# Gate product 3 behind arguments 3, and the copies and turns of the carry in other places: a state-space layer with a quantised feed-forward on eight cores

## The chip, the cores and the metric

The kernel runs on the 8 cores of one Trainium2 chip, as one program on all of them. Each core takes 256 tokens of one of four sequences; no core waits for another inside the program. The metric is the time of the slowest core in device microseconds. Engines are named as the profile names them: PE is TensorE's matmul (PEld its weight load), DVE is VectorE, ACT is ScalarE, POOL is GpSimd, SP the engine that issues the DMAs.

## What is computed

A layer norm, a selective state-space layer, a second layer norm and a feed-forward product with 4-bit weights, each with a residual. The change lies in the state-space layer:

```python
proj = hidden_states @ W_in.T
x, gate = (proj[..., :D_IN], proj[..., D_IN:])          # D_IN = 1024
...                                                     # convolution of 4 taps
x = jax.nn.silu(xc)
ssm = x @ W_x.T                                         # R = 32, N = 16
ts, Bm, Cm = (ssm[..., :R], ssm[..., R:R + N], ssm[..., R + N:])
...
dt = jax.nn.softplus(ts @ W_dt.T + b_dt)
A = -jnp.exp(A_log.astype(jnp.float32))
def step(state, inp):
    dt_t, B_t, C_t, u_t = inp
    dA = jnp.exp(dt_t[..., None] * A)
    state = state * dA + (dt_t * u_t)[..., None] * B_t[:, None, :]
    y = jnp.einsum('bdn,bn->bd', state, C_t)
    return (state, y)
...
y = ys.transpose(1, 0, 2) + x * D
y = y * jax.nn.silu(gate)
return y @ W_out.T
```

## The kernel before

**Tiles.** The 1024 channels are 8 tiles d of 128. A core owns 256 tokens and needs, for the state at their start, the 256 tokens before them (its history).

**The history of a tile** is not scanned. Four units h = 4d to 4d + 3 (two blocks of 128 tokens, two halves each) go through this path: TensorE multiplies the summed time steps `tail_dt` with a diagonal of A (`arguments(h)`, L721, into PSUM), ScalarE takes the exponential (`exponentials(h)`, L1053), VectorE weights it with the turned gain `dtu_t` (`weighted(h)`, L1316; five of the later units are weighted by GpSimd, L1565), TensorE contracts the weights with B (`contract(d, tb)`, L737, two per tile), ScalarE copies the result (`copy_carry_t(d)`, L1072), TensorE turns it with one small product (`turn_carry(d)`, L745), ScalarE copies the turned carry (`copy_carry(d)`, L1078), and GpSimd adds it to the first column of the gains (`enter(s)`, L1573).

**The own tokens of a tile** are scanned in four groups s = 4d to 4d + 3 of four states each, 32 groups in all: ScalarE makes the decays in one of two PSUM buffers (`decays(s)`, L1064 and L1066), GpSimd the gains (L1557), VectorE scans (L1328) and multiplies with C (L1338), TensorE sums the four states (`sum_group(s)`, L760, eight records), VectorE multiplies the sum of a tile with its gate (L1323). All engines walk through the same loop over s, each in an order that is written out by hand and kept strictly; semaphores stand between the engines.

**Around the loop.** TensorE also makes the eight gate products (`gate(m)`, L649) and the products of the next tile's time steps (`dt_product(d)`, L657, which waits for `copy_carry(d - 2)` because both use PSUM bank 7). ScalarE turns these into softplus parts (L1014 to L1034), GpSimd sums them (L373 to L393), and VectorE makes the tail sums (L1306). The gain of a tile is turned by TensorE (`turn_gain(d)`, L697) and copied by ScalarE (`copy_turned(d)`, L1042). Gate product 3 lies in bank 6, where the turned gain of tile 1 goes next, so `turn_gain(1)` waits for `gate_raw(3)` (L985), the copy of the gate product.

The Silu of the gates runs twice on ScalarE, on four tiles each, in groups 2 and 18 (`silu_gates`, L1082 to L1085), between two loads of a table set.

**Which waits matter for the change.** `arguments(3)` waits for the weighting of unit 1, since both units use one PSUM buffer; `contract(0, 1)` waits for `copy_turned(1)`; `copy_carry_t(d)` waits for the contractions of its tile; `turn_carry(d)` waits for that copy; `arguments(4)` waits for the tail sum of tile 1.

```python
elif m == 3:
    pe.wait_ge(first_soft, RELU_O)
...
elif d == 1:
    pe.wait_ge(g_raw, 4)
...
if tb == 1 or d >= 1:
    pe.wait_ge(tdtu_done, min(d + 2, DT))
```

Of the kernel before, what the change touches and what calls it, by code (L numbers as in the profile page):

```python
# [117 lines left out]
def build(nc, x, live_in, w_in, conv_w, conv_b, w_x, w_dt, a_log, d_skip, group_mean, w_out,  # L118
# [42 lines left out]
    LATE_GATES, GATE_TILES = 4, range(3, 7)  # L161
# [12 lines left out]
    with ExitStack() as ctx:  # L174
# [290 lines left out]
        with nc.Block() as block:  # L465
# [129 lines left out]
            def _(pe):  # L595
# [200 lines left out]
                turn_gain(0)  # L796
                arguments(1)
                arguments(2)
                gate(3)
                arguments(3)  # L800
                contract(0, 0)
                turn_gain(1)
                contract(0, 1)
                arguments(4)
                turn_carry(0)
                arguments(5)
                dt_product(2)
                for s in range(1, GROUPS + 1):
                    if s == CATCH_UP:
                        arguments(EARLY_EXP)  # L810
                        gate(LATE_GATES)
                    for h in UNITS_AT.get(s, ()):
                        if h != EARLY_EXP:
                            arguments(h)
                    for d in at_slot(s, 1):
                        if d == 1:
                            turn_carry(d)
                    for d in at_slot(s, 2):
                        if d > 1:
                            contract(d, 0)  # L820
                            contract(d, 1)
                    if 0 <= s - 1 < GROUPS:
                        sum_group(s - 1)
                    for d in at_slot(s, 2):
                        if d > 1:
                            turn_carry(d)
                    if s == 2:
                        turn_gain(2)
                    for d in at_slot(s, LEAD_TURN):
                        if d >= 3:  # L830
                            turn_gain(d)
                    for d in at_slot(s, LEAD_DT - 1):
                        if d in GATE_TILES[1:]:
                            gate(d + 1)
                    for d in at_slot(s, 2):
                        if d == 1:
                            contract(d, 0)
                            contract(d, 1)
                    for d in at_slot(s, LEAD_DT):
                        dt_product(d)  # L840
                    for d in OUT_SLOTS.get(s, ()):
                        out_product(d)
# [92 lines left out]
            def _(act):  # L935
# [174 lines left out]
                act.wait_ge(dt_done, 1)  # L1110
                act.activation(ln_one[:, :], less_one[:, :], ACT.Ln, bias=one[:, 0:1]).then_inc(soft_done, LN - EXP)
                exponentials(2)
                gate_raw(3)
                exponentials(3)
                copy_turned(1)
                decays(0)
                exponentials(4)
                copy_carry_t(0)
                copy_carry(0)
                skip_diagonal(0)  # L1120
                for s in range(GROUPS):
                    for d in at_slot(s, 1):
# [31 lines left out]
                    for d in at_slot(s, LEAD_TURN):  # L1154
                        if d >= 3:
                            copy_turned(d)
                    if s in SILU_SLOTS:
                        first = LATE_GATES * SILU_SLOTS.index(s)
                        silu_gates(first, first + LATE_GATES)
                    for d in at_slot(s, 2):  # L1160
                        if d:
                            skip_diagonal(d)
                            if d < DT - 1:
                                copy_carry_t(d)
                    for d in at_slot(s, LEAD_DT):
                        if d >= 3:
                            softplus_parts(d)
# [525 lines left out]
```

## Time and profile before

| what | value |
|---|---|
| time, median of 3 runs | 311.87 us (309.76 to 312.44) |
| the profiled execution | 310.61 us |
| its span, slowest core (core 0) | 308.8 us |
| spans of the cores | 304.3 to 308.8 us |
| busy, PE / DVE / ACT / POOL | 274.0 / 252.4 / 198.5 / 223.0 us |
| granted PE clock, mean of core 0 | 0.950 |
| DVE scan L1328, 32 times | 73.2 us, 2289 ns each |
| ACT exponentials L1053 into PSUM, 27 times | 27.3 us, 1012 ns each; 13.9 us idle before them |

The scans run from about 72 to 232 us of core 0's span; before lie the norm, the input products and the convolution, behind it the feed-forward product, in which PE is busy nearly all of the time. Busy times are averages over stages with different limits, so the rows below are read stage by stage: an engine's timeline gives start, duration, engine, line, operation, count and, in brackets, how long the engine was idle before and what released it. The granted clock is 1.00 at 2.4 GHz and 0.50 at 1.2 GHz.

### The profile page before, as it was taken

Reading aid. Unit: us, or ns where it says so; the run is one execution under the profiler, and the core shown is the slowest. Engines: PE = TensorE matmul, PEld = TensorE weight load, DVE = VectorE, ACT = ScalarE, POOL = GpSimd, SP = SyncE. Lnnn points to the kernel's source line nnn. Section 1 sums busy time; section 2 is a strip of 40 time slices with the busy share of each in tenths; the row PEclk is TensorE's granted clock in tenths of the full one; section 3 lists DMA queues with packets and bytes.
Section 4 is the critical chain, followed back from the end, with each engine's and each line's share of the span. In section 5 each row is a group of like instructions: output and inputs, shape, how many; then the busy total and the mean of one; then the engine's idle time right before and its main releaser. Section 6 shows DMA issues by size and latency. Waiting matters only on the chain.

```text
span 308.8 us, 4885 instructions; the slowest of 8 cores (304.3 to 308.8 us)
## 1 busy us (share of the span) xinstructions
PE 274.0 (89%) x1631; PEld 187.0 (61%) x1631; DVE 252.4 (82%) x301; ACT 198.5 (64%) x409; POOL 223.0 (72%) x213
## 2 busy tenths in 40 slices
PE   6899999983978799998998689989999789999994
PEld 2477755441554465665765346656555579999993
DVE  4696887756969898999999739999989799998832
ACT  3786667555898778878798768758724445444421
POOL 2598571276695798999999759997613679999740
PEclk9999999587599999999999687999999999999999
DMA  6853212797000000000000000005005345444001
GB/s 169 257 168 106 77 29 91 279 270 270 0 2 0 0 3 0 2 1 0 2 2 2 0 0 2 0 2 136 11 25 168 110 138 143 134 145 122 30 0 68
DMA packets 12321, 22.88 MB, mean 74 GB/s; under 512 B 2413, under 2 KB 3925, under 8 KB 12168
## 3 DMA queue, kind: packets, MB, share of 16 engines
q1 hardware_dynamic: 12296, 22.57, 24.3%
q8 instruction: 13, 0.21, 0.3%
q14 instruction: 12, 0.10, 0.1%
HBM read 21.60 MB, written 0.96 MB: 73 GB/s over the span
## 4 chain that ended last, share of the span: by engine, by line
PE 37%; POOL 22%; issue 15%; DVE 13%; ACT 8%; DMA 2%; SPq 1%; POOLq 0%; DVEq 0%; ACTq 0%
POOL gain L1557 9%; PE bank L51 7%; PE bank L53 7%; PE bank L52 7%; PE bank L721 5%; DVE bank L1328 4%; POOL e_hist L1565 3%; PE bank L760 3%; PE bank L649 2%; ACT bank L1066 2%; PE bank L792 2%; DMA gi<-g_idx 2%; POOL dt L383 2%; DVE e_hist L1316 2%; POOL a_diag L1511 1%
## 5 line engine op out<-in xcount | busy, mean ns | idle before, releaser
L1328 DVE TENSOR_TENSOR_SCAN bank<-bank,gain 128x1024 f32<-128x1024 f32 x32 | 73.2, 2289 | 6.5 <-POOL gain L1573 3.9
L1557 POOL TENSOR_TENSOR gain<-dtu_o,bb 128x1024 f32<-128x1024 f32 x32 | 75.4, 2362 | 2.3 <-DVE bank L1328 2.1
L760 PE MATMUL bank<-prod,ident 128*128 128x256 f32 x244 | 65.3, 413 | 1.0 <-POOL prod L1608 0.9
L760 PEld LDWEIGHTS bank<-prod,ident 128*128 128x128 f32 x244 | 47.9, 203 | 21.6 <-issue 8.8
L1066 ACT ACTIVATE bank<-dt,a_neg 128x255 f32<-128x255 f32 x128 | 53.0, 464 | 0.0
L721 PE MATMUL bank<-a_diag,tail_dt 32*128 32x512 f32 x128 | 38.8, 717 | 9.7 <-DVE e_hist L1316 9.2
L1316 DVE TENSOR_TENSOR e_hist<-bank,dtu_t 128x1024 f32<-128x1024 f32 x27 | 32.7, 1214 | 16.0 <-ACT bank L1053 16.0
L1338 DVE TENSOR_TENSOR prod<-bank,cc 128x1024 f32<-128x1024 f32 x32 | 38.9, 1215 | 1.1
L1053 ACT ACTIVATE bank<-bank 128x1024 f32<-128x1024 f32 x27 | 27.3, 1012 | 13.9 <-PE bank L721 13.9
L1621 POOL TENSOR_TENSOR wg_lo<-q,wg_hi 128x512 fp32r<-128x512 f32 (+1 forms) x14 | 17.4, 1252 | 10.9 <-ACT wg_hi L1178 10.8
L51 PE MATMUL bank<-xt_hi,wg_hi 128*128 128x256 f32 (+1 forms) x88 | 24.9, 283 | 0.0
L53 PE MATMUL bank<-xt_hi,wg_lo 128*128 128x256 f32 (+1 forms) x88 | 24.8, 282 | 0.0
L52 PE MATMUL bank<-xt_lo,wg_hi 128*128 128x256 f32 (+1 forms) x88 | 24.8, 282 | 0.0
L721 PEld LDWEIGHTS bank<-a_diag,tail_dt 32*128 32x128 f32 x128 | 10.5, 204 | 21.0 <-issue 20.1
L1256 DVE SCALAR_TENSOR_TENSOR xc<-bank,cw,xc 128x509 f32<-128x509 f32 (+2 forms) x24 | 18.0, 748 | 5.6 <-ACT xc L978 4.8
L373 POOL TENSOR_TENSOR dt<-dt,expo 128x512 f32<-128x512 f32 x7 | 8.9, 1269 | 16.9 <-ACT expo L1021 16.9
L649 PE MATMUL bank<-xt_own,wraw 128*128 128x256 f32 x64 | 18.3, 435 | 0.0
L737 PEld LDWEIGHTS bank<-e_hist,b_pad 128*32 128x32 f32 x512 | 13.4, 110 | 7.5 <-issue 4.1
L737 PE MATMUL bank<-e_hist,b_pad 128*32 128x128 f32 x512 | 15.9, 274 | 2.0 <-ACT dtu_t L1042 1.0
L51 PEld LDWEIGHTS bank<-xt_hi,wg_hi 128*128 128x128 f32 (+1 forms) x88 | 16.5, 188 | 1.3 <-issue 0.7
L1178 ACT ACTIVATE wg_hi<-q 128x512 fp32r<-128x512 f32 (+1 forms) x14 | 8.3, 593 | 13.8 <-DVE q L1434 13.8
L52 PEld LDWEIGHTS bank<-xt_lo,wg_hi 128*128 128x128 f32 (+1 forms) x88 | 16.5, 188 | 0.8
(206 smaller groups left out, 611.4 us busy)
## 6 DMA issues: line engine op xcount, KB each, us to landing
wraw<-w_in SPq DMA_DIRECT2D x16, 256.0 KB, 3.8
q<-qw_gu SPq DMA_DIRECT2D x12, 256.0 KB, 4.1
bb<-bc_scratch SPq DMA_DIRECT2D x4, 512.0 KB, 5.5
cc<-bc_scratch SPq DMA_DIRECT2D x4, 512.0 KB, 11.6
wo<-w_out SPq DMA_DIRECT2D x1, 2048.0 KB, 19.1
q_late<-qw_gu SPq DMA_DIRECT2D x8, 256.0 KB, 3.2
q_late<-qw_d SPq DMA_DIRECT2D x6, 256.0 KB, 4.2
x_raw<-x SPq DMA_DIRECT2D x4, 256.0 KB, 5.7
```

The costliest lines, as they stand in the source:

```text
L51: pe.matmul(out, hi_l, hi_r, start=start, stop=False, **kw)
L52: pe.matmul(out, hi_l, lo_r, start=False, stop=False, **kw)
L53: return pe.matmul(out, lo_l, hi_r, start=False, stop=stop, **kw)
L721: last = pe.matmul(args_of(h)[:, 512 * i:512 * (i + 1)], tail_dt[r, d % 2, P * tb:P * (tb + 1)], a_diag[r, d].rearrange("p n x -> p (n x)" ...
L737: last = pe.matmul(carry_tp[BLK * c:BLK * (c + 1), :], b_pad[:, tb, n, :], e_hist[(HB * d + tb) % RE][:, :, n, :], start=(tb == 0 and j == 0),
L760: last = pe.matmul(yp, ident[:, :], prod[:, s % RP, n, :], start=False, stop=(g4 == NG4 - 1 and n == count - 1))
L1053: act.activation(made, source, ACT.Exp).then_inc(exp_done, 1)
L1066: done = act.activation(by_state[:, n, 1:], dt[:, d % 3, HIST + 1:], ACT.Exp, scale=a_neg[:, d, 4 * g4 + n:4 * g4 + n + 1])
L1316: dve.tensor_tensor(product, args_of(h).rearrange("p (r n x) -> p r n x", r=2, n=NS), by_block, ALU.mult).then_inc(weighted_done, 1)
L1328: dve.tensor_tensor_scan(state[s % 2], state[s % 2], gain[:, s % RG].rearrange("p n t -> p (n t)"), 0.0, ALU.mult, ALU.add).then_inc(h_don ...
L1338: dve.tensor_tensor(prod[:, s % RP].rearrange("p n t -> p (n t)"), state[s % 2], cc[:, 4 * g4:4 * g4 + 4, :].rearrange("p n t -> p (n t)") ...
L1557: pool.tensor_tensor(gain[:, s % RG], dtu_o[:, d % 2:d % 2 + 1, :].broadcast_to([P, 4, OWN]), bb[:, 4 * g4:4 * g4 + 4, :], ALU.mult).then_ ...
```

## The change

Only the order in which TensorE and ScalarE issue their work is changed; no instruction is added or taken away, and VectorE, GpSimd and the DMAs keep their order.

```diff
@@ TensorE
                 arguments(2)
+                arguments(3)
                 gate(3)
-                arguments(3)
                 contract(0, 0)
                 turn_gain(1)
                 contract(0, 1)
+                turn_carry(0)
                 arguments(4)
-                turn_carry(0)
                 arguments(5)
...
-                    for d in at_slot(s, 1):
-                        if d == 1:
-                            turn_carry(d)
...
                     for d in at_slot(s, 2):
                         if d > 1:
                             turn_carry(d)
+                    for d in at_slot(s, 1):
+                        if d == 1:
+                            turn_carry(d)
@@ ScalarE
                 exponentials(2)
+                exponentials(3)
                 gate_raw(3)
-                exponentials(3)
                 copy_turned(1)
                 decays(0)
-                exponentials(4)
                 copy_carry_t(0)
                 copy_carry(0)
+                exponentials(4)
                 skip_diagonal(0)
...
-                    if s in SILU_SLOTS:
-                        first = LATE_GATES * SILU_SLOTS.index(s)
-                        silu_gates(first, first + LATE_GATES)
+                    if s == SILU_SLOTS[0]:
+                        silu_gates(0, LATE_GATES)
                     for d in at_slot(s, 2):
                         if d:
-                            skip_diagonal(d)
                             if d < DT - 1:
                                 copy_carry_t(d)
+                            skip_diagonal(d)
+                    if s == SILU_SLOTS[1]:
+                        silu_gates(LATE_GATES, 2 * LATE_GATES)
```

The start of the loop on TensorE, before the first scan, in the program's order; a line with - stands there before, with + after the change (L649 is gate product 3, L721 the arguments, two products for each unit, L737 the two contractions, L697 the turn of gain 1, L745 turn 0):

```order
 L721 MATMUL bank_3<-a_diag,tail_dt 128x512 x2
+L721 MATMUL bank_5<-a_diag,tail_dt 128x512 x2
 L649 MATMUL bank<-xt_own,wraw 128x256 x4
-L721 MATMUL bank_5<-a_diag,tail_dt 128x512 x2
 L737 MATMUL bank<-e_hist_60,b_pad 32x128 x16
 L697 MATMUL bank<-ident,dtu_h 128x128 x2
 L737 MATMUL bank<-e_hist_61,b_pad 32x128 x16
+L745 MATMUL bank<-pick_carry,carry_t 128x16
 L721 MATMUL bank_3<-a_diag,tail_dt 128x512 x2
-L745 MATMUL bank<-pick_carry,carry_t 128x16
 L721 MATMUL bank_5<-a_diag,tail_dt 128x512 x2
```

The gate product has moved from ahead of arguments 3 to between them and the first contraction, and turn 0 from behind arguments 4 to behind the second contraction.

The second Silu on ScalarE, in group 18, as it stands before the change, from the decays of group 19 on (L1005 is the skip diagonal, L1072 the copy carry_t, L1078 the copy of the turned carry):

```order
L1066 ACTIVATE bank_3<-dt,a_neg 128x255 x4
L1082 ACT_TABLE_LOAD
L1084 ACTIVATE g<-g 128x1024
L1085 ACT_TABLE_LOAD
L1005 ACTIVATE d_diag<-ident,dsk_sb 128x128
L1072 ACTIVATE carry_t<-bank 128x128
L1078 ACTIVATE carry<-bank 128x16
```

And after it:

```order
L1066 ACTIVATE bank_3<-dt,a_neg 128x255 x4
L1072 ACTIVATE carry_t<-bank 128x128
L1005 ACTIVATE d_diag<-ident,dsk_sb 128x128
L1082 ACT_TABLE_LOAD
L1084 ACTIVATE g<-g 128x1024
L1085 ACT_TABLE_LOAD
L1078 ACTIVATE carry<-bank 128x16
```

The copy carry_t and the diagonal, in this order, have moved ahead of the first table load; the copy of the turned carry stays behind the second.

Group 3 on TensorE (L760 is sum 2, L745 turn 1, L657 the product of the time steps of tile 3):

```order
 L721 MATMUL bank_5<-a_diag,tail_dt 128x512 x2
-L745 MATMUL bank<-pick_carry,carry_t 128x16
-L760 MATMUL bank<-prod,ident 128x256 x4
+L760 MATMUL bank<-prod,ident 128x256 x4
+L745 MATMUL bank<-pick_carry,carry_t 128x16
 L657 MATMUL bank<-ts,wd 128x512
```

Turn 1 has moved behind the sum.

## Rows read from the trace of the kernel before

**Rows 1.** The cores: span in us and mean granted clock.
```profile
core 0: 308.8 us, clock 0.950
...
core 2: 308.6 us, clock 0.945
```

**Rows 2.** Chain of waits, core 0: start us, us, what.
```profile
59.77 3.70 PE bank L649 x8
...
168.46 1.28 ACT L1082
...
172.12 0.40 ACT d_diag L1005
```

**Rows 3.** Timeline, core 0, VectorE: start, duration, operation, [idle before, releaser].
```profile
97.97 1.23 DVE L1316 TENSOR_TENSOR e_hist<-bank,dtu_t 128x1024 f32<-128x1024 f32 x1 [0.40 <-ACT bank L1053]
...
175.25 2.30 DVE L1328 TENSOR_TENSOR_SCAN bank<-bank,gain 128x1024 f32<-128x1024 f32 x1 [1.69 <-ACT bank L1066]
182.88 1.23 DVE L1316 TENSOR_TENSOR e_hist<-bank,dtu_t 128x1024 f32<-128x1024 f32 x1 [5.33 <-ACT bank L1053]
...
231.93 0.42 DVE L1323 TENSOR_TENSOR yg<-bank,g 128x256 f32<-128x256 f32 x1 [1.29 <-PE bank L760]
```

**Rows 4.** Timeline, core 0, ScalarE, groups 18 to 20.
```profile
166.78 1.66 ACT L1066 ACTIVATE bank<-dt,a_neg 128x255 f32<-128x255 f32 x4
...
172.43 0.26 ACT L1072 ACTIVATE carry_t<-bank 128x128 f32<-128x128 f32 x1
...
175.40 1.02 ACT L1053 ACTIVATE e_hist<-bank 128x1024 f32<-128x1024 f32 x1 [0.19 <-PE bank L721]
180.33 0.60 ACT L1014 ACTIVATE expo<-bank 128x512 f32<-128x512 f32 x1 [3.90 <-PE bank L657]
```

**Rows 5.** Timeline, core 0, TensorE, groups 18 and 19.
```profile
167.54 1.99 PE L760 MATMUL bank<-prod,ident 128*128 128x256 f32 x8
172.74 0.61 PE L745 MATMUL bank<-pick_carry,carry_t 128*128 128x16 f32 x2 [3.20 <-ACT carry_t L1072]
173.28 2.08 PE L721 MATMUL bank<-a_diag,tail_dt 32*128 32x512 f32 x4
175.29 3.78 PE L760 MATMUL bank<-prod,ident 128*128 128x256 f32 x8
```

**Rows 6.** Timeline, core 0, GpSimd, groups 19 and 20.
```profile
174.77 0.20 POOL L1573 TENSOR_TENSOR gain<-gain,carry 128x4 f32<-128x4 f32 x1
176.51 2.34 POOL L1565 TENSOR_TENSOR e_hist<-e_hist,dtu_t 128x1024 f32<-128x1024 f32 x1 [1.54 <-ACT e_hist L1053]
182.01 1.27 POOL L373 TENSOR_TENSOR dt<-dt,expo 128x512 f32<-128x512 f32 x1 [3.16 <-ACT expo L1021]
```

**Rows 7.** Timeline, core 2, TensorE, start of the loop.
```profile
58.28 1.99 PE L649 MATMUL bank<-xt_own,wraw 128*128 128x256 f32 x8
61.48 1.13 PE L721 MATMUL bank<-a_diag,tail_dt 32*128 32x512 f32 x4 [1.21 <-DVE e_hist L1316]
...
64.96 1.08 PE L737 MATMUL bank<-e_hist,b_pad 128*32 128x128 f32 x32 [0.98 <-DVE e_hist L1316]
...
68.39 0.40 PE L745 MATMUL bank<-pick_carry,carry_t 128*128 128x16 f32 x2 [1.29 <-ACT carry_t L1072]
```

**Rows 8.** Timeline, core 2, ScalarE, start of the loop.
```profile
64.02 0.39 ACT L1042 ACTIVATE dtu_t<-bank 128x256 f32<-128x256 f32 x1 [0.37 <-PE bank L697]
...
67.15 1.01 ACT L1053 ACTIVATE bank<-bank 128x1024 f32<-128x1024 f32 x1 [1.09 <-PE bank L721]
68.07 0.27 ACT L1072 ACTIVATE carry_t<-bank 128x128 f32<-128x128 f32 x1
```

**Rows 9.** Stretches, busy us, then PEclk; core 2's first, then core 0's.
```profile
58.20:61.40 3.20, 2.07 (x12) 1.44 (x8) 2.69 (x3) 2.73 (x5) 0.28 (x1) 1.00 1.05 376
...
53.30:63.30 10.00, 10.00 (x27) 4.74 (x25) 7.47 (x16) 5.87 (x10) 3.63 (x5) 0.50 0.77 254
172.80:179.00 6.20, 6.20 (x14) 3.47 (x15) 3.06 (x2) 2.85 (x7) 4.51 (x3) 0.50 0.00 0
```

## The prediction

> **What bounds the kernel now.** I read the cores first, then the chain of waits on the slowest one, then its timelines engine by engine, then the start of the loop on a core that is at full clock there. Core 0 sets the time with 308.8 us [rows 1]; the profiled execution took 310.6 us, so 1.8 us lie around the span, and it stands 1.3 us under the median of the runs shown (311.87).
>
> From the first scan on, VectorE takes its work strictly in program order and is nearly always busy, so the time that it idles there is time lost, unless a later wait takes it back. The longest two idle times stand together: 1.69 us before scan 20 and 5.33 us before the weighting of unit 26 [rows 3]. From there to the end of the loop it idles only once more (1.29 us for the last sum [rows 3]), so what is won before reaches the end. The chain of waits runs through the same place [rows 2]: the second Silu with its two table loads starts at 168.46, the skip diagonal at 172.12, and only behind these comes the copy carry_t, at 172.43 [rows 4]. TensorE has nothing to do from 169.53 until that copy (3.20 us), and afterwards runs at half clock: its arguments take 2.08 us, a sum 3.78 where the one before took 1.99 [rows 5, 9].
>
> The other place is the start of the loop. Scan 0 waits for the first carry, which comes after the turn L745. Core 0 was at half clock there from 53.3 to 63.3 us [rows 9] and its gate product 3 took 3.70 us [rows 2]; core 2, second slowest with 308.6 us [rows 1] and at full clock over this place, took 1.99 us for the same product [rows 7].
>
> **The change at the second Silu (group 18).** The copy of tile 5 moves from behind Silu and diagonal to just behind the decays, which end at 166.78 + 1.66 = 168.44 [rows 4]. From there, on core 0:
> - TensorE ends sum 17 at 169.53 and finds carry_t ready; the turn ends at about 169.9, the arguments of unit 25 at 171.0 (1.13 at full clock [rows 7]), sum 18 at 173.0 (1.99), against 173.3, 175.3 and 179.0 before [rows 5].
> - ScalarE does copy and diagonal (0.3 us each), then the Silu block, which took 172.12 - 168.46 = 3.66 us [rows 2], now 169.1 to 172.75. It then has the copy of the carry (to 172.9), decays 1.66 (to 174.6) and the exponential of unit 25, 1.02 us from 174.6, before from 175.40 [rows 4].
> - Product 7 of the time steps (L657) waits for the copied carry and for sum 18, so it runs from 173.0 to 174.1. The three softplus passes then follow the exponential at once, at 175.6 instead of 180.33, where ScalarE had waited 3.90 us [rows 4].
> - VectorE's weighting of unit 26 started 182.88 - 180.33 = 2.55 us after the first of these passes; now 178.15, which is 4.7 us earlier. GpSimd weights unit 25 from 175.7 to 178.0 (2.34 us) and goes on to the softplus sum at 178.0 instead of 182.01 [rows 6], 4.0 earlier. Scan 20 gains only 0.2, since its carry is entered by GpSimd at 174.77 after work that does not move [rows 6].
> - What is late next: the last softplus parts on GpSimd, for which VectorE's tail sum of tile 7 waits. The place is worth the smaller number: **4.0 us**. Bounds: 4.7 if GpSimd catches up, 3.4 if the clock falls in the thin stretch between product 7 and the arguments of unit 26, so that these take 2.08 instead of 1.13 us.
>
> The Silu starts 0.6 us later for it, which costs nothing: its result is wanted only by the gate of tile 4, past 180 us. The Trainium skill, "ScalarE: Activation LUTs", What ACT_TABLE_LOAD costs, puts a switch of table sets at about 2.66 us with its drain. The two switches and the Silu together took 3.66 us here, so the trace does not agree. With the page's figure the block would be an estimated 6.4 us and the gain 1.3.
>
> The other swaps of copy and diagonal (groups 2, 6, 10, 14, 22) bring the copy 0.3 us earlier. Where a sum product still stands ahead of the turn this is hidden behind it; without that cover it would be worth those 0.3 us at most.
>
> **Group 3.** Turn 1 moves behind sum 2, whose product is ready. The sum thus runs while TensorE would wait for carry_t. The copied carry comes 0.3 us later, which scan 4 has room for, since VectorE reaches it late. The following product, the softplus passes and the exponential of unit 9 come 0.4 us earlier, and VectorE waited exactly 0.40 us for that exponential [rows 3]: **0.4 us**, with nothing and 0.4 as bounds.
>
> **The start of the loop.** By core 2's rows, with the clock as it was: arguments 3 wait for the weighting of unit 1 and cannot start before 61.48. Until now gate product 3 lay in that wait (58.28 to 60.27, so only 1.21 us were idle) [rows 7]. Now TensorE idles from about 58.35, where the arguments ahead of it end, to 61.48, and the gate product runs behind arguments 3 (1.13), from 62.55 to 64.55. Queued behind it are the contraction (1.08) and the turn of gain 1 (0.4, by what lies between the contraction's end and 64.02), which needs the bank that the gate result is copied out of. So dtu_t is copied at 65.97 instead of 64.02 [rows 8]. The second contraction waits for that copy: 66.4 instead of 64.96 [rows 7]. The decays (1.66) stand behind it on ScalarE and end at 68.0. Against this, carry_t no longer waits for the exponential of unit 4 (67.15 to 68.16): it is copied at 67.9 instead of 68.07 [rows 8], and turn 0 follows at 68.2 instead of 68.39 [rows 7]. **The gain is 0.2 us.** The exponentials of units 4 and 5, now later, are covered by scan 0 (2.30 us, as in [rows 3]).
>
> That holds if the clock stays. From 58.2 to 61.4 it was 1.00 on core 2 [rows 9], with the gate product in 2 of the 3.2 us. With the product gone this stretch is empty, about as long as the wait of 3.20 us on core 0, behind which the clock stood at half (1.2 of 2.4 GHz) [rows 5, 9]. I therefore take it that the clock falls here. The arguments then take 2.08 us (61.5 to 63.55), the gate product up to 3.70 (to 67.2), the contraction ends at 68.25, the turn at 68.65, the dtu_t copy at 69.1, the decays at 70.75, carry_t at 71.0, and turn 0 starts at 71.1: **2.7 us later** than 68.39. Bounds: 1.5 if the fall comes late or the clock returns inside the gate product, 3.7 if contraction and turn are slow as well. Core 0 was at half clock already. It loses by the wait alone: the gate product ends 4 us later than before, the earlier arguments and the earlier carry give most of it back, and I put it at 1.3, between 0.3 and 2.3 us.
>
> The Trainium skill, "TensorE: Matmul & The Clock Gate", Loop structure matters more than you think, asks for matmuls back to back, since a burst that follows a long wait starts at the slow clock. It speaks against taking the gate product out of the wait. The fall after 169.53 agrees with it; no row shows this wait empty. By the rule the time is that of the forecast, without it that of the first rival.
>
> **Sum.** A core at full clock at the start: -4.0 - 0.4 + 2.7 = -1.7 us. Core 2 comes to 308.6 - 1.7 = 306.9. Core 0 comes to 308.8 - 4.4 + 1.3 = 305.7. The slowest is then at 306.9, the time 306.9 + 1.8 = **308.7 us**, 1.9 us (0.6%) under the profiled execution.
>
> **Rivals.**
> 1. The clock survives the empty wait. For it: it was 1.00 on core 2 although TensorE idled for 1.21 us of that stretch. Against it: the fall after 3.20 us. Core 0, with its own early fall, then sets the time: 308.8 - 4.4 + 0.3 + 1.8 = 306.5 us.
> 2. The other side: the clock falls in the wait and does not return until the first sums. Both contractions then take up to 2 x 1.08 us, so that the first ends at 69.4, the dtu_t copy at 70.5, the second contraction at 72.7, and turn 0 starts at 73.1, 4.7 us late; the arguments of units 4 and 5, now behind it, take 2.08 us each, and VectorE waits about another 0.8 us for unit 5: 5.5 us in all. For it: on core 0 the clock stayed down for 10 us at this place [rows 9]. Against it: it came back there as the gate product ended, at 63.3 us [rows 2, 9]. It decides as soon as the loss passes 4.4 us; core 2 comes to 309.7, the time to 311.5 us, slower than before.
> 3. The second place gives back half, because VectorE and GpSimd meet a wait behind 183 us that the trace of before hides: 2 us less, 310.7 us. Nothing in the rows speaks for it, since VectorE is busy through from 182.88.
>
> **How the numbers follow.** Forecast 0.50, rival 1 0.32, rival 2 0.10, rival 3 0.05, the rest 0.03. The forecast's own bounds (1.5 to 3.7, 3.4 to 4.7) give 306.8 to 310.3. The range runs from rival 1 with the higher gain, 305.8, to rival 2, 311.5. A measurement of this kernel tells about 1% from no change. Rival 1 is 1.3% faster, and of the forecast about a seventh lies beyond 1%: faster 0.37. Slower by over 1% needs rival 2 together with more: 0.06. Within 1%: 0.57.
>
> **What would show it.** Second place: TensorE's wait before turn 5 gone, sum 18 at 1.99 us, VectorE's 5.33 us before unit 26 shrunk to under 1.5. Group 3: the 0.40 us gone. Start: the wait before arguments 3 at 3.1 us instead of 1.21, the granted clock at 0.50 and gate product 3 nearer 3.7 than 2 us, scan 0 two to three us later on the cores that were at full clock. The prediction is wrong if the clock stays at 1.00 in that stretch, or if another wait of VectorE's between 183 and 232 us grows by what was won.

## The result, and the profile after

| what | before | changed |
|---|---|---|
| time, median of 8 runs each | 311.18 us (309.76 to 312.44) | 308.13 us (307.52 to 309.42) |
| ratio of the two, 95% interval | | 0.9906 (0.9877 to 0.9934) |
| the profiled execution | 310.61 us | 308.99 us |
| span of the slowest core | 308.8 us (core 0) | 307.2 us (core 1) |
| mean span of the eight cores | 306.7 us | 305.4 us |
| busy, PE / DVE / ACT / POOL | 274.0 / 252.4 / 198.5 / 223.0 us | 273.1 / 252.9 / 198.0 / 222.8 us |

The change is faster by 0.9%, with an interval that lies between 0.7 and 1.2%. The time of 308.13 us is 0.6 under the 308.7 that was forecast. The program has a second, slower state in some of its executions, with a lower granted clock on some cores, and all medians here and below are of executions outside it. The engines are as busy as before; what changed is where they wait. The cores of the changed kernel, span in us and mean granted clock (core 0 and core 2 answer to [rows 1]):

```profile
core 0: 305.1 us, clock 0.955
core 1: 307.2 us, clock 0.944
core 2: 303.7 us, clock 0.961
```

To see where the time went, I measured six stretches of each core's timelines. The table gives the mean over the cores (first row of before: cores 1 to 7, since core 0 was at half clock there):

| stretch | before | changed | difference |
|---|---|---|---|
| TensorE, start of arguments 3 to start of turn 0 | 6.91 | 8.65 | +1.74 |
| VectorE, start of scan 0 to scan 4 | 22.44 | 23.11 | +0.67 |
| scan 4 to scan 8 | 22.40 | 22.09 | -0.31 |
| scan 8 to scan 20 | 58.45 | 58.27 | -0.18 |
| scan 20 to scan 31 | 50.48 | 47.02 | -3.46 |
| scan 31 to the end | 83.07 | 83.04 | -0.03 |

So the second Silu's place gained, the start of the loop lost, and in between little happened on the mean. Below, a fall means that a core's granted clock goes from 1.00 to 0.50.

**The second Silu's place.** Timeline of TensorE, core 0, changed kernel (start, duration, operation, [idle before, releaser]), against [rows 5]:

```profile
167.44 1.99 PE L760 MATMUL bank<-prod,ident 128*128 128x256 f32 x8
169.27 0.29 PE L745 MATMUL bank<-pick_carry,carry_t 128*128 128x16 f32 x2
169.49 1.13 PE L721 MATMUL bank<-a_diag,tail_dt 32*128 32x512 f32 x4
170.55 1.99 PE L760 MATMUL bank<-prod,ident 128*128 128x256 f32 x8
172.75 1.12 PE L657 MATMUL bank<-ts,wd 33*128 33x512 f32 x2 [0.20 <-ACT carry L1078]
175.42 1.57 PE L721 MATMUL bank<-a_diag,tail_dt 32*128 32x512 f32 x4 [1.56 <-ACT e_hist L1053]
176.93 3.19 PE L760 MATMUL bank<-prod,ident 128*128 128x256 f32 x8
```

The turn follows the sum at once: the wait of 3.20 us is gone, and arguments and sum 18 run at full clock (1.13 and 1.99 us). But there is a new wait, 1.56 us before arguments 26, and behind it the clock is at half again: the arguments take 1.57 and sum 19 takes 3.19 us.

ScalarE, GpSimd and VectorE of the same core at that place, against [rows 4, 6, 3]:

```profile
168.27 0.26 ACT L1072 ACTIVATE carry_t<-bank 128x128 f32<-128x128 f32 x1
...
168.84 1.28 ACT L1082 ACT_TABLE_LOAD   x1
...
172.51 0.18 ACT L1078 ACTIVATE carry<-bank 128x16 f32<-128x16 f32 x1
...
175.18 0.58 ACT L1014 ACTIVATE expo<-bank 128x512 f32<-128x512 f32 x1
```

```profile
174.68 0.20 POOL L1574 TENSOR_TENSOR gain<-gain,carry 128x4 f32<-128x4 f32 x1
175.36 2.35 POOL L1566 TENSOR_TENSOR e_hist<-e_hist,dtu_t 128x1024 f32<-128x1024 f32 x1 [0.48 <-ACT e_hist L1053]
177.67 1.26 POOL L373 TENSOR_TENSOR dt<-dt,expo 128x512 f32<-128x512 f32 x1
```

```profile
97.24 1.21 DVE L1317 TENSOR_TENSOR e_hist<-bank,dtu_t 128x1024 f32<-128x1024 f32 x1
...
174.97 2.30 DVE L1329 TENSOR_TENSOR_SCAN bank<-bank,gain 128x1024 f32<-128x1024 f32 x1 [1.51 <-POOL gain L1574]
178.08 1.23 DVE L1317 TENSOR_TENSOR e_hist<-bank,dtu_t 128x1024 f32<-128x1024 f32 x1 [0.80 <-ACT bank L1053]
...
183.28 0.69 DVE L1307 TENSOR_TENSOR_SCAN tail_dt<-one,dt 128x256 f32<-128x256 f32 x1 [0.31 <-POOL dt L386]
...
197.06 1.23 DVE L1317 TENSOR_TENSOR e_hist<-bank,dtu_t 128x1024 f32<-128x1024 f32 x1 [0.54 <-ACT bank L1053]
...
228.20 0.42 DVE L1324 TENSOR_TENSOR yg<-bank,g 128x256 f32<-128x256 f32 x1 [1.29 <-PE bank L760]
```

Core 0 starts sum 17 at 167.44 us, where it was 167.54 before, so the times at this place can be set side by side. VectorE's 5.33 us before unit 26 have become 0.80. From scan 20 to the last sum it was 231.93 - 175.25 = 56.68 us [rows 3] and is 228.20 - 174.97 = 53.23. The first line shows unit 9 (97.24) with no wait ahead of it, where there were 0.40 us.

**The start of the loop.** TensorE, core 2, against [rows 7]; then the granted clock of core 2 in stretches (busy us of each engine, then PEclk), against [rows 9]:

```profile
60.38 1.13 PE L721 MATMUL bank<-a_diag,tail_dt 32*128 32x512 f32 x4 [3.16 <-DVE e_hist L1317]
61.44 3.30 PE L649 MATMUL bank<-xt_own,wraw 128*128 128x256 f32 x8
64.67 1.41 PE L737 MATMUL bank<-e_hist,b_pad 128*32 128x128 f32 x32
...
67.01 1.08 PE L737 MATMUL bank<-e_hist,b_pad 128*32 128x128 f32 x32 [0.57 <-ACT dtu_t L1042]
68.76 0.40 PE L745 MATMUL bank<-pick_carry,carry_t 128*128 128x16 f32 x2 [0.67 <-ACT carry_t L1072]
```

```profile
57.20:60.40 3.20, 0.04 (x6) 0.05 (x2) 3.04 (x5) 2.71 (x5) 1.11 (x2) 1.00 0.90 335
...
62.10:65.30 3.20, 3.20 (x19) 2.16 (x21) 1.83 (x3) 0.84 (x2) 2.91 (x4) 0.50 0.97 268
...
72.30:82.30 10.00, 7.43 (x16) 4.23 (x18) 10.00 (x8) 8.22 (x18) 7.31 (x8) 0.50 0.36 135
...
103.00:106.20 3.20, 3.20 (x8) 2.58 (x9) 2.36 (x3) 2.97 (x7) 3.06 (x5) 0.50 0.00 0
```

The wait before arguments 3 is 3.16 us and almost empty (TensorE 0.04 us busy in it). The clock is still 1.00 in the wait and through arguments 3, and stands at half just behind, so the gate product takes 3.30 us instead of 1.99. From arguments 3 to turn 0 it is 8.38 us; on cores 1 and 7, where arguments 3 are slow as well, it is 9.48 and 9.41. VectorE shows the loss: 5.77 us before scan 0 where it was 4.30 on core 2.

### The profile page after: what moved, and what is told of

It reads as the page before. It is cut to its first block, busy times and chain, and to the rows that moved or that the text cites. A ratio compares the mean times of both kernels' runs of the same rounds, so it can differ in the third digit from the quotient of the medians.

```text
span 307.2 us, 4885 instructions; the slowest of 8 cores (303.7 to 307.2 us)
## 1 busy us (share of the span) xinstructions
PE 273.1 (89%) x1631; PEld 188.8 (61%) x1631; DVE 252.9 (82%) x301; ACT 198.0 (64%) x409; POOL 222.8 (73%) x213
## 4 chain that ended last, share of the span: by engine, by line
PE 43%; DVE 17%; POOL 15%; issue 13%; ACT 8%; DMA 3%; SPq 0%; POOLq 0%; DVEq 0%; ACTq 0%
PE bank L51 8%; PE bank L53 8%; PE bank L52 8%; POOL gain L1558 6%; PE bank L760 5%; DVE bank L1329 5%; PE bank L721 4%; PE bank L737 3%; DMA x_raw<-x 3%; POOL e_hist L1566 2%; ACT bank L1066 2%; DVE e_hist L1317 2%; PE bank L792 2%; POOL dt L383 1%; DVE prod L1339 1%
## 5 line engine op out<-in xcount | busy, mean ns | idle before, releaser
L760 PE MATMUL bank<-prod,ident 128*128 128x256 f32 x244 | 64.0, 407 | 1.0 <-POOL prod L1609 0.9
L760 PEld LDWEIGHTS bank<-prod,ident 128*128 128x128 f32 x244 | 47.5, 202 | 22.2 <-issue 8.7
L721 PE MATMUL bank<-a_diag,tail_dt 32*128 32x512 f32 x128 | 36.6, 681 | 13.0 <-DVE e_hist L1317 11.4
L721 PEld LDWEIGHTS bank<-a_diag,tail_dt 32*128 32x128 f32 x128 | 10.0, 194 | 23.8 <-issue 23.2
L737 PEld LDWEIGHTS bank<-e_hist,b_pad 128*32 128x32 f32 x512 | 14.7, 117 | 7.2 <-issue 5.6
L737 PE MATMUL bank<-e_hist,b_pad 128*32 128x128 f32 x512 | 17.5, 292 | 1.6 <-ACT dtu_t L1042 1.6
L649 PE MATMUL bank<-xt_own,wraw 128*128 128x256 f32 x64 | 17.3, 418 | 0.0
```

The lines of the kernel that those rows point to most:

```text
L721: last = pe.matmul(args_of(h)[:, 512 * i:512 * (i + 1)], tail_dt[r, d % 2, P * tb:P * (tb + 1)], a_diag[r, d].rearrange("p n x -> p (n x)" ...
L737: last = pe.matmul(carry_tp[BLK * c:BLK * (c + 1), :], b_pad[:, tb, n, :], e_hist[(HB * d + tb) % RE][:, :, n, :], start=(tb == 0 and j == 0),
L760: last = pe.matmul(yp, ident[:, :], prod[:, s % RP, n, :], start=False, stop=(g4 == NG4 - 1 and n == count - 1))
```

## The experiments

All ran beside the kernel before. Experiments 1 to 4 share a median of 311.05 us for it (15 runs), experiments 5 to 8 one of 311.0 us (11 runs). Stretches and cores are those of one profiled execution of each kernel.

### 1. The second Silu's place alone

```diff
-                    if s in SILU_SLOTS:
-                        first = LATE_GATES * SILU_SLOTS.index(s)
-                        silu_gates(first, first + LATE_GATES)
+                    if s == SILU_SLOTS[0]:
+                        silu_gates(0, LATE_GATES)
                     for d in at_slot(s, 2):
                         if d:
-                            skip_diagonal(d)
                             if d < DT - 1:
                                 copy_carry_t(d)
+                            skip_diagonal(d)
+                    if s == SILU_SLOTS[1]:
+                        silu_gates(LATE_GATES, 2 * LATE_GATES)
```

> The kernel before with the ScalarE pieces in the loop alone: carry_t copied ahead of the skip diagonal in every slot, and the second Silu behind both. Mine: TensorE's wait of 3.2 us before turn 5 is gone, VectorE's 5.33 us before unit 26 falls to about 0.8, the stretch from scan 20 to the last sum is 3.4 us shorter (53.3 instead of 56.7 us, as in the changed kernel), and the start of the loop is as it was, with 4.3 us idle before scan 0 on cores at full clock: time 311.2 - 3.6 = 307.6 us, so 0.4 us or more under the changed kernel. Rival, that the stretch got shorter only because the clock fell at other times there than before: scan 20 to the last sum stays above 55 us here, time 310 us or more.

Measured: 305.02 us (304.79 to 305.77), ratio 0.9814 (0.9786 to 0.9841). Scan 20 to scan 31 takes 47.06 us (mean), as in the changed kernel, so the place itself gives what it gave there, whatever is done to the start. But the time fell by 6.0 us, not by 3.6: this one piece is 3.1 us faster than the whole change. The other 2.4 us were unexplained; experiment 7 is about them.

### 2. The start alone

```diff
-                gate(3)
                 arguments(3)
+                gate(3)
...
+                turn_carry(0)
                 arguments(4)
-                turn_carry(0)
```

(and exponentials, copies of ScalarE accordingly, as in the change)

> The kernel before with the start of the loop alone: gate product 3 behind arguments 3, turn 0 ahead of arguments 4. Mine: the wait before arguments 3 is 3.1 us on every core, the granted clock falls in it or just behind it, from the start of arguments 3 to turn 0 it is 8.4 us or more (6.91 on core 2 of the kernel before), VectorE idles 5.8 us before scan 0 where it was 4.30, and the time is 1 to 2 us over the kernel before, 312.2 to 313.2 us. Rival, that the start is neutral or a gain (the change's own purpose): 6.7 us from arguments 3 to turn 0, idle before scan 0 at 4.2, time 311 us.

Measured: 312.11 us, ratio 1.0037 (1.0012 to 1.0062). The wait before arguments 3 is 3.13 to 3.16 us on all cores, and arguments 3 to turn 0 takes 8.37 to 8.39 us on five cores and 9.39 to 10.01 on three. The start does cost. Its price in time, 1.1 us, is below that of its stretches.

### 3. Gate product 3 back in the wait

The changed kernel with

```diff
                 arguments(2)
-                arguments(3)
                 gate(3)
+                arguments(3)
```

(and the copy and the exponential of ScalarE accordingly)

> The changed kernel with the one piece undone: gate product 3 stands ahead of arguments 3 again, in the wait, and turn 0 stays ahead of arguments 4. Mine: the clock stays at full over the wait; carry_t, no longer behind the exponential of unit 4, is copied when the decays end, about 2 us after the second contraction starts; turn 0 then stands 4.9 us behind arguments 3 (8.4 in the changed kernel, 6.91 before); GpSimd's first gain (ends at 67.65 on core 2 before) ends last, so VectorE idles about 2.4 us before scan 0 instead of 5.77. That is 3.3 us off the changed kernel: 304.8 us (303.7 to 305.8), under both kernels. Rival, that the later arguments 4 and 5 take the gain back: VectorE waits 1 us or more for unit 4 or 5 behind scan 0, time 306.5 us or more.

Measured: 304.49 us, ratio 0.9796 (0.977 to 0.9823); 3.6 us under the changed kernel. TensorE and VectorE of core 2:

```profile
58.61 1.99 PE L649 MATMUL bank<-xt_own,wraw 128*128 128x256 f32 x8
61.82 1.13 PE L721 MATMUL bank<-a_diag,tail_dt 32*128 32x512 f32 x4 [1.21 <-DVE e_hist L1317]
...
66.78 0.40 PE L745 MATMUL bank<-pick_carry,carry_t 128*128 128x16 f32 x2 [0.40 <-ACT carry_t L1072]
```

```profile
68.38 2.30 DVE L1329 TENSOR_TENSOR_SCAN bank<-bank,gain 128x1024 f32<-128x1024 f32 x1 [2.53 <-POOL gain L1574]
```

From arguments 3 to turn 0 it is 4.96 or 4.97 us on all eight cores, and VectorE idles 2.53 us before scan 0. The two pieces of the start are opposites: turn 0 ahead of arguments 4 brings 6.91 - 4.96 = 1.95 us on this stretch, gate product 3 behind arguments 3 takes this and more away.

### 4. The gate product twice

The changed kernel with

```diff
                 arguments(2)
+                gate(3, False)
                 arguments(3)
                 gate(3)
```

(`False` leaves out the semaphore count behind the first of the two products)

> The changed kernel with gate product 3 computed twice, once in the wait before arguments 3, with no count, and again behind arguments 3: the wait is filled, the order behind it is that of the change. Mine, if the clock is what costs: no fall to half there, the second product takes 1.99 us, 6.7 us from arguments 3 to turn 0 and 4.1 us idle before scan 0, so 1.6 us under the changed kernel on cores that lost one stretch and 2.6 on those that lost two: 306.3 us. Rival, that it is the order (the product ahead of the contraction) and not the clock: 8 us or more from arguments 3 to turn 0, VectorE's idle before scan 0 stays at 5.8 us, time 308 us.

Measured: 306.23 us, ratio 0.9859 (0.9818 to 0.9901); the profiled execution, of 309.25 us, is the slowest of the six. TensorE of core 1 and of core 0:

```profile
59.91 1.99 PE L649 MATMUL bank<-xt_own,wraw 128*128 128x256 f32 x8
63.12 1.13 PE L722 MATMUL bank<-a_diag,tail_dt 32*128 32x512 f32 x4 [1.21 <-DVE e_hist L1319]
64.17 1.99 PE L649 MATMUL bank<-xt_own,wraw 128*128 128x256 f32 x8
...
69.87 0.40 PE L746 MATMUL bank<-pick_carry,carry_t 128*128 128x16 f32 x2 [0.67 <-ACT carry_t L1074]
```

```profile
59.70 1.13 PE L722 MATMUL bank<-a_diag,tail_dt 32*128 32x512 f32 x4 [1.24 <-DVE e_hist L1319]
60.76 3.35 PE L649 MATMUL bank<-xt_own,wraw 128*128 128x256 f32 x8
...
68.07 0.40 PE L746 MATMUL bank<-pick_carry,carry_t 128*128 128x16 f32 x2 [0.67 <-ACT carry_t L1074]
```

On five cores the second product runs in 1.99 us and arguments 3 to turn 0 takes 6.75 us, as expected if the clock is what costs. On three cores (0, 3, 5) the clock fell there all the same, and it is 8.37 to 8.44 us. So gate product 3 behind arguments 3 costs 6.75 - 4.96 = 1.79 us by its order (it stands ahead of the first contraction), and another 8.38 - 6.75 = 1.63 us where the clock falls. So the emptied wait is one cause of the fall, but not the only one: why the clock fell on three cores although the wait was filled stays open.

### 5 and 6. Turn 1 behind sum 2, without it and with it

Experiment 5 is experiment 1 with turn 0 ahead of arguments 4 added; it is also experiment 3 without turn 1 behind sum 2. Experiment 6 is experiment 1 with only turn 1 behind sum 2 added:

```diff
-                    for d in at_slot(s, 1):
-                        if d == 1:
-                            turn_carry(d)
...
                     for d in at_slot(s, 2):
                         if d > 1:
                             turn_carry(d)
+                    for d in at_slot(s, 1):
+                        if d == 1:
+                            turn_carry(d)
```

> The second Silu's place of the first experiment with turn 0 ahead of arguments 4, and nothing else: the changed kernel without gate product 3 behind arguments 3 and without turn 1 behind sum 2. Beside the third experiment it tells what turn 1 behind sum 2 does. Mine now: that piece costs, because TensorE comes 0.4 us earlier into the wait before arguments 11, which grows from 0.98 to 1.40 us, and the clock falls at about 103 us on nearly every core; without it scans 4 to 8 take 21.2 us instead of 21.6 and no core shows that fall: 304.2 us, 0.5 under the third experiment. Rival, that the piece is the gain of 0.4 us that the prediction gives it: 305.1 us, above the third experiment.

> The second Silu's place of the first experiment with turn 1 behind sum 2, and nothing else. Mine now: the wait before arguments 11 is 1.40 us instead of 0.98, the clock falls at about 103 us on most cores, scans 4 to 8 take 21.6 us instead of 21.2, and the time is 305.5 us, 0.4 over the first experiment. Rival, the prediction's: VectorE's 0.4 us before unit 9 are gone and stay won: scans 4 to 8 at 20.9 us, 304.7 us.

Measured: experiment 5 takes 304.13 us, ratio 0.9775 (0.9742 to 0.9807); experiment 6 takes 305.45 us, ratio 0.9819 (0.979 to 0.9847). So with the piece the time is 0.4 us longer in both pairs (304.49 - 304.13 and 305.45 - 305.02). The intervals overlap in both, so a cost is likely but not shown; the gain of 0.4 us did not come in either. TensorE of the changed kernel (core 2), then of experiment 5 (core 1), behind sum 3 (arguments 10, arguments 11, sum 4; the expectations call the first of them arguments 11):

```profile
97.09 1.13 PE L721 MATMUL bank<-a_diag,tail_dt 32*128 32x512 f32 x4 [1.40 <-DVE e_hist L1317]
...
101.87 1.13 PE L721 MATMUL bank<-a_diag,tail_dt 32*128 32x512 f32 x4 [1.73 <-DVE e_hist L1317]
...
103.94 3.08 PE L760 MATMUL bank<-prod,ident 128*128 128x256 f32 x8
```

```profile
92.69 1.13 PE L721 MATMUL bank<-a_diag,tail_dt 32*128 32x512 f32 x4 [0.98 <-DVE e_hist L1317]
...
97.48 1.13 PE L721 MATMUL bank<-a_diag,tail_dt 32*128 32x512 f32 x4 [1.73 <-DVE e_hist L1317]
...
99.07 1.89 PE L760 MATMUL bank<-prod,ident 128*128 128x256 f32 x8
```

With the piece TensorE is early at arguments 10, which wait for VectorE in either case: 1.40 us instead of 0.98. The wait before arguments 11 is 1.73 us in both. About there the clock falls. Cores with half clock somewhere between 93 and 110 us: changed kernel 8 of 8, experiment 3 also 8, experiment 6 has 6; without the piece, experiment 5 has 4, where none was expected, and experiment 1 has 1. Not every fall there costs: on five cores of experiment 6 scans 4 to 8 take 20.97 to 21.03 us against 21.20 in experiment 1, so there the piece is worth 0.2 us. On the other three they take 21.66, 23.45 and 23.47. All eight cores of experiment 6 wait 1.40 us before arguments 10, so the longer wait is not enough by itself for a fall that costs.

### 7. Group 18 alone

The kernel before with copy and diagonal exchanged in group 18 and the second Silu behind them; in the other slots the diagonal stays first (the lines of the Silu are those of experiment 1):

```diff
...
-                            skip_diagonal(d)
+                            if s != SILU_SLOTS[1]:
+                                skip_diagonal(d)
                             if d < DT - 1:
                                 copy_carry_t(d)
+                            if s == SILU_SLOTS[1]:
+                                skip_diagonal(d)
```

> The kernel before with copy and diagonal ahead of the second Silu in group 18 alone; in the slots of the other tiles the diagonal stays ahead of the copy. The first experiment won 6.1 us where 3.4 lie behind scan 20. Mine: the rest comes from the other slots, above all that of tile 1, where TensorE's wait before turn 1 is 1.15 us with the diagonal first and 0.86 with the copy first, so that in the kernel before the clock falls on some cores at about 90 and 103 us (2.3 us between scans 4 and 8 each time) and in the first experiment on hardly any. Here such cores are back, and the time is 307.5 us. Rival, that the other slots bring their 0.3 us and no more: 305.4 us.

Measured: 306.95 us, ratio 0.9864 (0.9827 to 0.9901), 1.9 us above experiment 1; the two intervals overlap slightly. TensorE at turn 1, experiment 7 and then experiment 1, core 2 of each:

```profile
88.74 0.40 PE L745 MATMUL bank<-pick_carry,carry_t 128*128 128x16 f32 x2 [1.14 <-ACT carry_t L1072]
88.99 3.33 PE L760 MATMUL bank<-prod,ident 128*128 128x256 f32 x8
```

```profile
87.47 0.39 PE L745 MATMUL bank<-pick_carry,carry_t 128*128 128x16 f32 x2 [0.86 <-ACT carry_t L1072]
87.71 1.97 PE L760 MATMUL bank<-prod,ident 128*128 128x256 f32 x8
```

Where the copy stands 0.28 us earlier, the clock holds at turn 1. In experiment 7 six of eight cores fall to half between 88 and 102 us, and their scans 4 to 8 take 23.78 to 24.42 us; the other two, without the fall, take 21.48 and 21.49. In experiment 1 no core falls at that place, and it is 21.19 or 21.20 on seven. In the kernel before, cores 1, 2 and 7 had this fall (23.78 to 24.21 us). The longer wait makes the fall likelier and does not decide it: with 1.14 or 1.15 us before turn 1 the clock falls there on ten cores of 24 (six here, three in the kernel before, one in experiment 2), with 0.85 or 0.86 us on none of 16 (experiments 1 and 5). Group 18 by itself is thus worth 4.1 us, and the exchange in the slot of tile 1 most of the other 2: scans 8 to 20 and 20 to 31 are the same in experiments 7 and 1 within 0.1 us.

### 8. The wait behind product 2 filled

Experiment 3 with seven products of the identity with the own tokens ahead of the product of tile 2's time steps:

```diff
                         pe.wait_ge(carry_done, d - 1)
+                    if d == 2:
+                        for k in range(7):
+                            pe.matmul(dtp[d][:, 0:OWN], ident[:, :], xt_own[:, k % KH, :], start=True, stop=True)
                     pe.matmul(dtp[d]...
```

> The third experiment with seven products of the identity with the own tokens (3.3 us of TensorE's time) put ahead of the time-step product of tile 2, into the 3.8 us for which TensorE waits there before arguments 6; what they write is overwritten by that product. Mine: the half-clock stretch of 10 us from about 70 us on is gone or begins later than 76, the first sum takes 1.9 us instead of 3.6 and arguments 6 1.13 instead of 2.08, scans 0 to 4 take 21.5 us instead of 23.2: 303.0 us. Rival, that the fall comes from the work of the convolution's end before 68 us or that the loop is bound by VectorE there anyway: scans 0 to 4 above 22.8 us, 304.7 us.

Measured: 304.97 us, ratio 0.9803 (0.9776 to 0.9831): nothing gained on experiment 3 (304.49). Stretches of core 6 (busy us, PEclk):

```profile
70.00:80.00 10.00, 7.66 (x29) 4.21 (x28) 9.84 (x8) 9.44 (x21) 7.45 (x7) 1.00 0.62 249
82.30:85.30 3.00, 3.00 (x48) 2.18 (x40) 2.61 (x2) 2.96 (x5) 3.00 (x4) 0.52 0.02 5
```

The half-clock stretch from 70 us on is gone on all eight cores, so the wait behind product 2 is its cause. But six cores fall at 81 to 84 us instead, in the next place where TensorE has little to do (it waits there for the turned gain of tile 2), and scans 0 to 4 take 23.15 to 24.81 us on them. On the two without that fall, 0 and 1, it is 21.89. My number missed because I had not asked where the clock would fall next. No filling of that wait was tried.

| kernel | time | mean: scans 0 to 4 | 4 to 8 | 20 to 31 |
|---|---|---|---|---|
| before | 311.05 | 22.44 | 22.40 | 50.48 |
| changed | 308.13 | 23.11 | 22.09 | 47.02 |
| 1, Silu's place | 305.02 | 22.42 | 21.28 | 47.06 |
| 2, start | 312.11 | 22.96 | 22.14 | 50.41 |
| 3, gate product back | 304.49 | 23.16 | 21.86 | 47.03 |
| 4, gate product twice | 306.23 | 22.59 | 21.45 | 47.33 |
| 5, place and turn 0 | 304.13 | 22.73 | 21.73 | 46.95 |
| 6, place and turn 1 | 305.45 | 22.45 | 21.69 | 47.07 |
| 7, group 18 | 306.95 | 22.21 | 23.35 | 47.13 |
| 8, filled | 304.97 | 23.25 | 21.66 | 47.07 |

Experiment 5 has the lowest median, 304.13 us, 6.9 us under the kernel before and 4 under the changed one; the intervals of experiments 1, 3, 6 and 8 overlap with its own.

The pieces do not add up. Experiment 1 gives -6.0 us, experiment 2 gives +1.1, and turn 1 behind sum 2 gives +0.4 (experiment 6 against 1); the sum is -4.5, and the whole change is -3.05. Of the 1.5 us between them the stretches place 0.7 between scans 4 and 8: there the pieces, each against its own kernel without it, make -1.1 - 0.3 + 0.4 = -1.0 us, and the whole makes -0.3. The rest was not found.

## Why the prediction was right or wrong

**The time** came out 0.6 us below the forecast and inside the range. The two large terms, the second Silu's place and the start, were found in the trace with their mechanisms; the term of group 3 and the one of the other swaps failed. That the number is so near is luck in part: the forecast lay 1.9 us under the profiled execution, the median fell by 3.05, and the forecast names core 2 as the slowest with 306.9 us, while core 2 came to 303.7 and core 1 set the time with 307.2.

**The second Silu's place: mechanism right, size a little high.** The steps came almost to the time named for them: product 7 at 172.75 (said 173.0), the first softplus pass at 175.18 (175.6), GpSimd's softplus sum at 177.67 (178.0), unit 26 at 178.08 (178.15), VectorE's wait 0.80 (under 1.5), scan 20 0.28 us earlier (0.2). The term was 4.0 us with 3.4 as bound if the clock falls behind product 7. It fell there ahead of the end of arguments 26 on six cores, and scan 20 to scan 31 gained 3.46 us on the mean. The cores split: 46.49 us on cores 4 and 6, which run arguments 26 in 1.13 us, and 47.14 to 47.28 on the other six. The larger gain is 50.48 - 46.49 = 4.0. So the condition of the bound was the likelier case. Its size does not follow from its own rows: 4.0 - (2.08 - 1.13) is 3.05, and the arguments took 1.57 us and not 2.08. Cores 4 and 6 are also the two whose scans 4 to 8 take 23.55 and 23.46 us, against 21.62 to 21.65 on the others, so they had lost more there than they win here. Why the two go together stays open.

**The other swaps: wrong.** "Without that cover it would be worth those 0.3 us at most" is the sentence that failed. In the slot of tile 1 the turn had no sum ahead of it, so the 0.28 us shortened a wait of TensorE's behind which the clock fell on some cores of the kernel before. Experiment 7 against 1 puts the swaps at 1.9 us. This comes from a change in the clock, which the prediction did not consider for this piece. In the changed kernel turn 1 stands behind sum 2 anyway, so there the fall at about 90 us is avoided twice over.

**Group 3: the gain did not come.** The 0.40 us before unit 9 did go, as named, but they came back. TensorE waits 1.40 instead of 0.98 us before arguments 10, the clock falls soon after, and VectorE's wait before unit 12 is 1.24 us on core 0, where it was 0.67. Instead of -0.4 the time with the piece is 0.4 us longer in both pairs of experiments 5 and 6, within their noise; on cores without a costly fall 0.2 us of the gain stay. I had priced the time won by the wait that it removes and not asked which wait it lengthens.

**The start: mechanism right, size high, and it has a second part.** The wait before arguments 3 is 3.16 us (said 3.1), and the clock falls, as forecast against rival 1. It falls later than I took it: arguments 3 still take 1.13 to 1.16 us on four cores, and the contractions are mostly at full clock again. So turn 0 is 1.47 us late on six cores and about 2.5 on two, where the term was 2.7 with 1.5 as lower bound. The term of core 0 (+1.3, for a core that is at half clock there already) met no case: in the changed kernel core 0 was at full clock over the wait. The sum without the clock was -0.2 us, and experiment 4 shows 6.75 - 6.91 = -0.16. That small number hid two large ones, +1.79 for the gate product's place and -1.95 for turn 0's; costed apart, they would have shown that turn 0's half is the one to keep. Its 1.95 us are a gain at this place and not in the time: experiment 5 is 0.9 us under experiment 1, with intervals that overlap, since scans 0 to 8 get longer (22.73 + 21.73 against 22.42 + 21.28 us).

What the step left out is behind scan 0. TensorE, core 2, product 2 and arguments 6, before and then changed:

```profile
69.79 2.07 PE L657 MATMUL bank<-ts,wd 33*128 33x512 f32 x2
...
74.50 2.07 PE L721 MATMUL bank<-a_diag,tail_dt 32*128 32x512 f32 x4 [2.64 <-DVE e_hist L1316]
```

```profile
70.16 1.12 PE L657 MATMUL bank<-ts,wd 33*128 33x512 f32 x2
...
74.87 2.08 PE L721 MATMUL bank<-a_diag,tail_dt 32*128 32x512 f32 x4 [3.59 <-DVE e_hist L1317]
```

The wait is 3.59 us instead of 2.64, but only because product 2 is at full clock now: from its start to arguments 6 it is 4.71 us in both, and arguments 6 start 4.68 or 4.69 us behind scan 0 on every core of both kernels. What moved is the fall. The stretch at half clock, 10 us in both kernels on this core, begins about 2 us behind scan 0 (72.2 and 70.18), where it began with scan 0 before, so that it covers more of the first sum and of the arguments behind it: scans 0 to 4 take 0.67 us longer on the mean. This goes with turn 0: product 2 runs in 1.12 us on 39 of 40 cores of the kernels with turn 0 ahead of arguments 4 (changed, 2, 3, 4 and 5), and on 2 of 32 without it (before, 1, 6 and 7). Scans 0 to 4 are 22.59 to 23.16 us on the mean in those five and 22.21 to 22.45 in these four.

The Trainium skill, "TensorE: Matmul & The Clock Gate", Loop structure matters more than you think, spoke against moving the product out of the wait. By that rule the time was that of the forecast. The traces agree for the emptied wait, where the gate product took 3.11 to 3.78 us on all eight cores; with the wait filled, in experiment 4, it took 1.99 us on five cores and 3.14 to 3.68 on three.

**Rivals.** Rival 1 (the clock survives) is refuted by all eight cores, although its time, 306.5, is not far from the result. Rival 2 (half clock until the first sums, +5.5) did not occur: the largest loss to turn 0 is 2.57 us. Rival 3 (half of the place given back) did not occur either; VectorE's new waits behind 183 us are 0.31 and 0.54 us.

**Against the time.** For a core at full clock the sum was -1.7 us. The stretches of the table above give 1.74 + 0.67 - 0.31 - 0.18 - 3.46 - 0.03 = -1.6. The time fell by 3.05, since it is that of the slowest of eight cores. Over 26 executions of the kernel before and 8 of the changed one, the mean span of the eight cores falls from 306.7 to 304.9 us, by 1.7, and the span of the slowest from 309.2 to 306.5, by 2.7; the slowest stood 4.7 us above the fastest core and now stands 3.1 above it. In the profiled execution of the kernel before, three cores had lost 2.3 us or more to falls between 88 and 107 us and core 0 was at half clock from 53.3 to 63.3. The sum left out what the change does to the cores that the clock disturbs, so that part of the gain was not forecast.

## What to carry to other kernels

Cost each piece of a reordering apart, even where the pieces meet at one wait: here a term of -0.2 us was +1.79 and -1.95, and the better half alone, with the Silu's place, is 4 us faster than the whole. The Silu's place alone is 3.1 us faster than the whole. When a producer is made earlier, look for the wait of its engine that grows by as much; on TensorE that can cost more than it brings, because here the products behind such waits often ran at half clock. Where the slowest of several equal cores sets the time, read all of them: a place that disturbs three cores in eight is part of the price.

## What the runs showed of the hardware

TensorE's clock reacts to small shifts: with a wait of 1.14 us before turn 1 it fell there on ten cores of 24, with 0.86 us on none of 16, and a core of experiment 7 with this fall lost 2.3 us or more between scans 4 and 8. And a filled wait can move the fall instead of removing it (experiment 8: from about 70 us to 81 to 84 us on six cores of eight). Cores that run the same program at nearly the same times fall at different places: in experiment 4 three did and five did not. The Trainium skill, "TensorE: Matmul & The Clock Gate", What's actually happening, says that the same kernel runs a different number of slow products from one run to the next; the cores of this one execution differ in the same way, with 3.35 and 1.99 us for the same product.

The two table loads around the second Silu and the Silu itself took 172.51 - 168.84 = 3.67 us in the changed kernel, as before (3.66), with no gap between them. The Trainium skill, "ScalarE: Activation LUTs", What ACT_TABLE_LOAD costs, puts one switch with its drain at 2.66 us; both traces show 1.28 us for a load and no drain behind it, and here the measurement decides.
